# Output projection of a cross-attention block from fp16 parts instead of fp32r parts, with the residual scaled on ScalarE

**Profiler page.** How to read it: one execution, slowest core, us unless ns; L and a number is a source line. 1 busy time by engine, 2 the same in 40 slices (tenths; PEclk the granted TensorE clock), 3 DMA queues, 4 the chain that set the end, 5 groups by cost and what they waited for, 6 DMA issues and landing times. The chain is left out here.

```text
span 1083.8 us, 18315 instructions
## 1 busy us (share of the span) xinstructions
PE 1049.3 (97%) x6391; PEld 617.6 (57%) x6421; DVE 857.0 (79%) x1426; ACT 752.1 (69%) x905; POOL 532.3 (49%) x445
## 2 busy tenths in 40 slices
PE   8779999999999999999998899999999999999998
PEld 6646666767776667777754544444444444344444
DVE  5888989899888898777767778777777877777576
ACT  4577888888888888888777375666657564875550
POOL 5878877798777887677552000000000000386485
PEclk9989999999999999999999999999999999999999
DMA  7434667667655555652147356767673313899995
GB/s 248 137 98 122 186 186 186 194 184 207 172 164 175 169 176 159 189 152 74 68 153 231 108 205 223 253 213 262 214 245 96 112 25 97 343 415 426 425 398 223
DMA packets 121609, 214.40 MB, mean 198 GB/s; under 512 B 59056, under 2 KB 68144, under 8 KB 110384
## 3 DMA queue, kind: packets, MB, share of 16 engines
q1 hardware_dynamic: 118640, 184.41, 52.9%
q10 hardware_dynamic: 2880, 28.84, 6.4%
HBM read 134.26 MB, written 66.75 MB: 185 GB/s over the span
## 5 line engine op out<-in xcount | busy, mean ns | idle before, releaser
L1324 POOL TENSOR_TENSOR x<-x,c_y 128x512 f32<-128x512 f32 x32 | 53.8, 1714 | 365.9 <-DVE c_y L1368 348.6
L1096 ACT ACTIVATE e_sg<-e_G,x_gus 128x512 f32<-128x512 f32 x176 | 119.1, 685 | 114.5 <-PE e_G L1208 110.7
L961 PE MATMUL a_Q<-a_xT,wq 128*128 128x512 f32 x732 | 186.4, 403 | 1.2 <-DVE wq L663 1.2
L1168 DVE SCALAR_TENSOR_TENSOR h<-e_U,x_gus,e_sg 128x512 f32<-128x512 f32 x176 | 131.9, 749 | 69.8 <-PE e_U L1212 40.8
L504 POOL TENSOR_TENSOR a_pl<-a_pr,a_ph 77x1024 f16<-77x1024 f32 x60 | 129.0, 2150 | 113.4 <-DVE a_pl L730 73.7
L1208 PE MATMUL e_G<-e_cT,gu 128*128 128x512 bf16 x690 | 178.8, 379 | 0.7
L1212 PE MATMUL e_U<-e_cT,gu 128*128 128x512 bf16 x689 | 178.6, 379 | 0.7
L918 PE MATMUL a_O<-a_wo,a_aT 128*128 128x512 f32 x720 | 176.8, 395 | 0.6 <-POOL a_aT L494 0.6
L961 PEld LDWEIGHTS a_Q<-a_xT,wq 128*128 128x128 f32 x732 | 134.0, 190 | 47.6 <-issue 19.1
L569 ACT ACTIVATE a_pr<-a_S,a_ebias 77x2048 f32<-77x2048 f32 x64 | 125.9, 1967 | 45.3 <-PE a_S L941 43.6
L918 PEld LDWEIGHTS a_O<-a_wo,a_aT 128*128 128x128 f32 x720 | 133.4, 189 | 28.8 <-issue 3.3
(11 more groups left out here) (188 smaller groups left out, 1547.7 us busy)
## 6 DMA issues: line engine op xcount, KB each, us to landing
x<-x_d SPq DMA_DIRECT2D x24, 1024.0 KB, 6.3
h_d<-h SPq DMA_DIRECT2D x20, 1024.0 KB, 4.1
a_xr<-in_x SPq DMA_DIRECT2D x64, 256.0 KB, 3.5
a_xt<-in_xT SPq DMA_DIRECT2D x64, 256.0 KB, 3.8
x_d<-a_xr SPq DMA_DIRECT2D x64, 256.0 KB, 2.5
a_xs<-in_x SPq DMA_DIRECT2D x60, 256.0 KB, 3.8
h<-h_d ACTq DMA_DIRECT2D x10, 1536.0 KB, 24.5
h<-h_d ACTq DMA_DIRECT2D x10, 1280.0 KB, 27.7
```

Of the source, the lines that this page charges most:

```text
L961: mm = nc.tensor.matmul(q_bank(n.n)[:], wq[:, wp, j, P * n.g:P * (n.g + 1)], xT[:, n.par, xp, j], start=(ins == 0), stop=(ins == 3 * KT - 1))
L1096: nc.scalar.activation(sg[:, s], G[:, t % GU], ACT.Silu, scale=gus[:, t:t + 1]).then_inc(silued, 1)
L1168: nc.vector.scalar_tensor_tensor(out=h[:, place(u, p), t], in0=U[:, t % GU], scalar=gus[:, IT + t:IT + t + 1], in1=sg[:, s], op0=ALU.mult, ...
```

**Starting point.**

- median of 3 runs: 1085.98 us (1085.36 to 1088.84)
- the profiled execution: 1086.07 us, span 1083.8 us
- TensorE matmul busy: 1049.3 us (97%)
- VectorE busy: 857.0 us (79%)
- ScalarE busy: 752.1 us (69%)
- GpSimd busy: 532.3 us (49%)

**Reference program.**

```
# x: (4, 2048, 512), ctx: (4, 77, 512); Wq, Wo: 512 x 512, 16 heads of 32
x = x + attention(layernorm(x), ctx, ctx; Q, K, V all by Wq) @ Wo.T
y = layernorm(x)
xq = int8_fake_quant(y, one scale for the tensor)
h = silu(xq @ wg.T) * (xq @ wu.T)      # weights fake-quantized by row, inner width 1408
x = x + int8_fake_quant(h, one scale) @ wd.T
```

**Modification.**

`wo` and both parts of `aT` become fp16. So that the parts stay in fp16's range, everything is brought to one global scale `osc`: the largest magnitude of a partition of Wo times the scale `sv` of the values, its maximum over the partitions (through a TensorE transpose), times 2^-14. Wo is multiplied by `sv / osc` when it is cut in two, and the attention product no longer is multiplied by `sv`. ScalarE multiplies each residual tile `xr` by `1 / osc`, one slot ahead of its use, and the final sum is multiplied by `osc` in the instruction that also takes the maximum. Wo is measured by VectorE in slots -2 to 1 and cut in slots 3 to 7, the low part now by VectorE instead of GpSimd; before, it was cut by ScalarE and GpSimd in slots -1 to 3. The pads keep the other tiles where they were.

```diff
-        wo = sb("a_wo", [P, 2, KT, D], F32R)
+        wo = sb("a_wo", [P, 2, KT, D], F16)
+        wo32 = sb("a_wo32", [P, KT, D])
-        aT = sb("a_aT", [P, 2, 2, KT, TOK], F32R)
+        aT = sb("a_aT", [P, 2, 2, KT, TOK], F16)
...
 # sync: load_weight
-                    if w.i < 2:
-                        sp.wait_ge(wo_lo, KT)
-                    else:
+                    if w.i >= 2:
...
 # gpsimd
-                    if 0 <= k < KT:
-                        pool.wait_ge(wo_hi, k + 1)
-                        nc.gpsimd.tensor_tensor(wo[:, 1, k], wo32[:, k], wo[:, 0, k].bitcast(F32), ALU.subtract).then_inc(wo_lo, 1)
...
 # scalar
+                    if (n := at(k, -6)):
+                        if n.n == 0:
+                            act.wait_ge(statted, TT)
+                        act.wait_ge(xr_in[n.g], 16 * (n.block + 1))
+                        nc.scalar.activation(xr[:, n.g], xr[:, n.g], ACT.Copy, scale=ob[:, 0:1]).then_inc(xr_scaled, 1)
...
-                    if -1 <= k < KT - 1:
-                        act.wait_ge(w_in, 16)
-                        nc.scalar.activation(wo[:, 0, k + 1], wo32[:, k + 1], ACT.Copy).then_inc(wo_hi, 1)
+                    if 0 <= (j := k - WO_FROM) < KT:
+                        act.wait_ge(scales, 4)
+                        nc.scalar.activation(wo[:, 0, j], wo32[:, j], ACT.Copy, scale=ws[:, 0:1]).then_inc(wo_hi, 1)
...
 # vector
+                        nc.vector.tensor_tensor(wsv[:], wtop[:], sv[:], ALU.mult).then_inc(scales, 1)
+                    if k == WO_FROM:
+
+                        dve.wait_ge(pro_turned, 2)
+                        nc.vector.tensor_reduce(gtop[:], O[:, 0:P], AX.X, ALU.max).then_inc(scales, 1)
+                        dve.wait_ge(scales, 3)
+                        own.step(nc.vector.tensor_scalar(osc[:], gtop[:], 0.5 ** WO_BITS, 1.0e-30, ALU.mult, ALU.max))
+                        own.step(nc.vector.reciprocal(ob[:], osc[:]))
+                        nc.vector.tensor_tensor(ws[:], sv[:], ob[:], ALU.mult).then_inc(scales, 1)
+                    if 0 <= (j := k - WO_FROM - 1) < KT:
+                        dve.wait_ge(wo_hi, j + 1)
+                        nc.vector.scalar_tensor_tensor(out=wo[:, 1, j], in0=wo32[:, j], scalar=ws[:, 0:1], in1=wo[:, 0, j],
+                                                       op0=ALU.mult, op1=ALU.subtract).then_inc(wo_lo, 1)
...
-                        nc.vector.scalar_tensor_tensor(out=att[:], in0=A[:], scalar=sv[:, 0:1], in1=rcp[:],
-                                                       op0=ALU.mult, op1=ALU.mult).then_inc(att_rdy, 1)
+                        nc.vector.tensor_tensor(att[:], A[:], rcp[:], ALU.mult).then_inc(att_rdy, 1)
...
+                    if -2 <= k < KT - 2:
+                        if k == -2:
+                            dve.wait_ge(w_in, 16)
+                        own.step(nc.vector.tensor_reduce(wm[:, k + 2:k + 3], wo32[:, k + 2], AX.X, ALU.max, apply_absolute_value=True))
+                        if k == KT - 3:
+                            own.step(nc.vector.tensor_reduce(wtop[:], wm[:], AX.X, ALU.max))
...
-                        dve.wait_ge(xr_in[n.g], 16 * (n.block + 1))
+                        dve.wait_ge(xr_scaled, n.n + 1)
...
-                        nc.vector.tensor_tensor_reduce(t, projection(n), t, 1.0, -3.0e38, ALU.add, ALU.max,
+                        nc.vector.tensor_tensor_reduce(t, projection(n), t, osc[:, 0:1], -3.0e38, ALU.add, ALU.max,
...
 # tensor
+                    if b == 1:
+                        pe.wait_ge(scales, 3)
+                def turn_wo():
+
+                    pe.wait_ge(scales, 2)
+                    nc.tensor.transpose(O[:, 0:P], wsv[:].to_broadcast([P, P]), id32[:]).then_inc(pro_turned, 1)
+                    if k == V_SLOTS[0]:
+                        turn_wo()
```

More of the change, by code:

```diff
@@ L179 @@
 V_SLOTS = (2, 3, 4, 6)
+WO_FROM, WO_BITS = 3, 14
 SQ = 32
@@ L236, in attend @@
             ks = tmp("p_ks", [P, GROUPS, NK])
-        aT = sb("a_aT", [P, 2, 2, KT, TOK], F32R)
+        aT = sb("a_aT", [P, 2, 2, KT, TOK], F16)
+        sb("a_pad0", [P, D])
+        sb("a_pad", [P, 2048])
+        wm = sb("a_wm", [P, KT])
+        wtop, wsv, gtop, osc, ob, ws = (sb("a_" + n, [P, 1]) for n in ("wtop", "wsv", "gtop", "osc", "ob", "ws"))
+        sb("a_pad2", [P, 2 * KT * TOK - D - 2048 - KT - 6])
         pr = sb("a_pr", [KEYS, HG, TOK])
@@ L258, in attend @@
         esig = sb("a_esig", [P, 2])
-        with ExitStack() as pro:
-            wo32 = pro.enter_context(nc.sbuf_tensor("p_wo32", [P, KT, D], F32))
         wraw = sb("w_raw", [P, 2, D])
@@ L298, in attend @@
         xl_own, xr0_rdy, k32_rdy = sem("a_xl_own"), sem("a_xr0_rdy"), sem("a_k32_rdy")
-        ph_a, ph_b, pl_a, pl_b, v_hi, v_lo, iv_rdy, k_scaled, rt_rdy, own_p = (sem("a_" + n) for n in (
-            "ph_a", "ph_b", "pl_a", "pl_b", "v_hi", "v_lo", "iv_rdy", "k_scaled", "rt_rdy", "own_p"))
+        ph_a, ph_b, pl_a, pl_b, v_hi, v_lo, scales, k_scaled, rt_rdy, own_p = (sem("a_" + n) for n in (
+            "ph_a", "ph_b", "pl_a", "pl_b", "v_hi", "v_lo", "scales", "k_scaled", "rt_rdy", "own_p"))
         w_measured, w_scaled, w_coded, w_cast = (sem("w_" + n) for n in ("measured", "scaled", "coded", "cast"))
-        (w_in, c_in, wo_hi, wo_lo, consts, mx_zero, statted, r0_rdy, rs_rdy, rs_out, r_turned, rsb_rdy,
+        (w_in, c_in, wo_hi, wo_lo, consts, xr_scaled, statted, r0_rdy, rs_rdy, rs_out, r_turned, rsb_rdy,
          xT_h, xT_l, q_done, q_scaled, qT_h, qT_l, scored, m_scored, maxed, m_turned, mT_rdy, exped,
-         summed, valued, ln_done, rcp_rdy, att_rdy, aT_h, aT_l, projected, x1_rdy, mom_rdy, wsum, centred,
+         summed, valued, ln_done, rcp_rdy, att_rdy, aT_h, aT_l, projected, x1_rdy, mom_rdy, pro_turned, centred,
          wc_hi, wc_lo, own_d, own_a) = (sem("a_" + n) for n in (
-             "w_in", "c_in", "wo_hi", "wo_lo", "consts", "mx_zero", "statted", "r0_rdy", "rs_rdy", "rs_out", "r_turned", "rsb_rdy",
+             "w_in", "c_in", "wo_hi", "wo_lo", "consts", "xr_scaled", "statted", "r0_rdy", "rs_rdy", "rs_out", "r_turned", "rsb_rdy",
              "xT_h", "xT_l", "q_done", "q_scaled", "qT_h", "qT_l", "scored", "m_scored", "maxed", "m_turned", "mT_rdy", "exped",
-             "summed", "valued", "ln_done", "rcp_rdy", "att_rdy", "aT_h", "aT_l", "projected", "x1_rdy", "mom_rdy", "wsum", "centred",
+             "summed", "valued", "ln_done", "rcp_rdy", "att_rdy", "aT_h", "aT_l", "projected", "x1_rdy", "mom_rdy", "pro_turned", "centred",
              "wc_hi", "wc_lo", "own_d", "own_a"))
@@ L475, in _ @@
                 nc.gpsimd.memset(epsb[:], EPS).then_inc(consts, 1)
-                nc.gpsimd.memset(mx[:], 0.0).then_inc(mx_zero, 1)
+                nc.gpsimd.memset(mx[:], 0.0).then_inc(consts, 1)
                 nc.gpsimd.memset(ones[:], 1.0).then_inc(consts, 1)
@@ L493, in _ @@
                         pool.wait_ge(aT_h, n.n + 1)
-                        nc.gpsimd.tensor_tensor(aT[:, n.par, 1, n.g], att[:], aT[:, n.par, 0, n.g].bitcast(F32),
-                                                ALU.subtract).then_inc(aT_l, 1)
+                        nc.gpsimd.tensor_tensor(aT[:, n.par, 1, n.g], att[:], aT[:, n.par, 0, n.g], ALU.subtract).then_inc(aT_l, 1)
                     for n in [n for n in (at(k, 4), at(k, 3)) if n and (n.n <= 5) == (n.n == k + 4)]:
@@ L576, in _ @@
                     if k == V_SLOTS[0]:
-                        act.wait_ge(iv_rdy, 1)
+                        act.wait_ge(scales, 1)
                         nc.scalar.activation(ks[:], k32[:], ACT.Copy, scale=iv[:, 0:1]).then_inc(k_scaled, 1)
@@ L682, in _ @@
                     if k == -6:
-                        dve.wait_ge(wsum, 1)
+                        dve.wait_ge(pro_turned, 1)
                         for j in range(KT):
@@ L722, in _ @@
                         own.step(nc.vector.tensor_scalar(sv[:], kmax[:], 0.5 ** V_BITS, 1.0e-30, ALU.mult, ALU.max))
-                        nc.vector.reciprocal(iv[:], sv[:]).then_inc(iv_rdy, 1)
+                        nc.vector.reciprocal(iv[:], sv[:]).then_inc(scales, 1)
+                        nc.vector.tensor_tensor(wsv[:], wtop[:], sv[:], ALU.mult).then_inc(scales, 1)
[10 more added lines that the diff above has]
+                                                       op0=ALU.mult, op1=ALU.subtract).then_inc(wo_lo, 1)
                     if (n := at(k, -2)):
@@ L742, in _ @@
                         if n.n == 0:
-                            dve.wait_ge(mx_zero, 1)
+                            dve.wait_ge(consts, 3)
                         after(dve, m_turned, n.block)
@@ L760, in _ @@
                             dve.wait_ge(aT_h, STEPS)
-                            nc.vector.tensor_tensor(aT[:, done.par, 1, done.g], att[:], aT[:, done.par, 0, done.g].bitcast(F32),
-                                                    ALU.subtract).then_inc(aT_l, 1)
```

(5 more changed lines are left out.)

**Effect.** About level: a run takes 0.49% less time than it did.

| | before | after |
|---|---|---|
| median, 6 runs each | 1086.8 us (1085.36 to 1088.84) | 1081.56 us (1080.4 to 1083.05) |
| ratio of the times | | 0.9951 (95%: 0.9941 to 0.9962) |
| span of the profiled execution | 1083.8 us | 1079.1 us |

The change makes the kernel 0.5% faster: half of the 1% that was forecast, and inside the range. From about 600 us on the two traces run alike; the 4.7 us between the spans are all there when the last exponential of the attention stage starts (586.40 us before, 581.72 us after).

What follows compares the result with a forecast made beforehand. TensorE was taken to bound the attention stage: 13.7 us gained on the projection matmuls, less 3 us lost at the start, gave -11 us. Likeliest 1075 us, range 1070 to 1083.

Steps and rivals of the forecast that it cites:

- The step that failed: Attention stage, output projection: 12 matmuls fall from 236 to 216 ns each, 0.24 us a step, 13.7 us over about 57.
- The mechanism: Attention stage, 100 to 500 us: TensorE never waits, so the price of its instructions sets the time.
- the weight loads: Output projection: fp32r weight loads take 189 ns, against 98 ns in the down projection with bf16 operands.
- ScalarE's scaling: Attention steps: one more 128x512 scaling, starting 0.52 us apart, fits ScalarE's idle 0.21 + 0.93 us.
- strongest rival: Attention steps: half of ScalarE's extra 0.6 us, 0.3 over 57 steps, outweighs the gain; about 1092 us; slower given 0.05.
- The start: Start-up: measuring Wo (4 x 0.65 us), its low part (4 x 0.74), transpose round trip; 3 us taken as lost.

**Why the kernel gained half of what was forecast.**

**The main cause of the gain.** TensorE is busy for at least 99.49 of each 100 us from 100 to 500 us, and the 12 projection matmuls of a step start every 216 ns in fp16 where they started every 228 ns in fp32r. Over 51 steps, counted from the softmax's eighth exponential to its 59th (there is one in each step; from 113.17 to 547.81 us instead of 110.13 to 552.00), a step shrank from 8.664 to 8.522 us, by 0.142 us or 12 x 12 ns. With nothing changed but the two operands' types, a step took 8.527 us and the kernel 1078.97 us (ratio 0.9929, 0.9914 to 0.9944). The changed kernel has the same gain per step, loses 2.4 us (by the medians) to 3 us (by the trace) at its start, and takes 1081.56 us.

**The step that failed.** The forecast had the 12 matmuls at 236 ns each before and 216 after, 0.24 us a step, 13.7 us over 57 steps. The 236 ns were the 2.83 us from the first projection matmul to the next train's first, divided by 12. That stretch holds 12 pitches of 228 ns and a handover of 0.09 us, and the handover stayed. The comparison value, 216 ns, was busy time over count of the down projection. Its matmuls also start 216 ns apart, so that value held no such handover. With like taken against like, the trace of the kernel before alone gave (2.90 - 0.39) / 11 = 228 ns from a train of 2.90 us whose last matmul took 0.39; that is 0.14 us a step and 57 x 0.14 = 8.0 us. The mechanism was right; the term was 1.7 times too large (0.24 us a step against 0.142 measured).

The Trainium skill, page "TensorE: Matmul & The Clock Gate", section "Wait — 56ns, not 53.3ns?", has 215.7 ns from start to start of warm matmuls of 512 columns. The trace agrees for fp16: 216 ns.

**Why fp32r is slower is open.** The forecast set the weight loads (98 ns against 189) beside the pitch. With only 64 columns of weights loaded in the kernel before, a load took 134 ns instead of 188, the pitch was 230 ns, and the time stayed (ratio 1.0005). So the 12 ns do not shrink with the load's length in that range, and they may belong to the fp32r matmul itself or to its kind of load. No run parted those two, and none had an fp32r load as short as 98 ns.

The Trainium skill, page "TensorE: Matmul & The Clock Gate", section "Weight-path perf modes — Fast Weight Load (FWL) and DoubleRow", has the fast weight load engage for 128 weights of a type other than FP32. The trace fits that for the load, 98 ns in fp16 and 188 in fp32r, without showing which mode was on; shortening the fp32r load to 134 ns did not change the time.

**ScalarE's scaling was free, as forecast.** The forecast's strongest rival, 0.3 us lost to it in each step, did not come. The scaling takes 0.71 us a step, 0.1 us more than the plain copies beside it. Leaving it out changed a step from 8.522 to 8.523 us (the kernel took 1080.99 us, ratio 0.9940, with an interval that overlaps that of the whole change). It fills waits for the scores and the attention product, which total 49.3 us from 100 to 500 us without it and 22.6 us with it.

**The start cost about what was forecast.** The forecast took 3 us. The changed kernel is 3.04 us late at its eighth exponential, of which about 0.8 us was there before any changed instruction; the start scatters by about 1 us from one kernel's trace to another's. By the medians, the change of types alone gains 2.4 us more than the whole change, with intervals that just touch. So the account by the trace is 3.04 lost, 7.23 gained over 51 steps, 0.5 more gained in the last few: 4.7 us. That the 3 us came out is partly luck. The forecast put measuring Wo at 4 x 0.65 us and its low part at 4 x 0.74; no cost of the measuring could be shown, and the low part took nearly three times its price.

**Where in the start.** The strongest item is VectorE's forming of Wo's low part. Its four instructions read two operands from SBUF and take 0.75 to 3.18 us, 8.5 us in all instead of the 3.0 us that the forecast had. Without them the stretch from the fourth to the seventh exponential took 27.60 us instead of 29.15, as long as in the kernel before (27.52), and the kernel 1079.7 us (ratio 0.9935, 0.9912 to 0.9957, which overlaps that of the whole change). Leaving out the measuring of Wo (1081.03 us, ratio 0.9947) gave nothing back that can be told from scatter.

They are drawn out beside GpSimd's instructions. The 3.18 us instruction started during one of GpSimd's subtractions and ran over the next two. With the measuring of Wo left out, a VectorE product of only 128x4 elements took 3.85 us and ended within 0.01 us of the end of GpSimd's run. The Trainium skill, page "SBUF — State Buffer", section "SBUF: two separate sides", has VectorE instructions with two SBUF inputs and GpSimd ones that read SBUF contend for a shared pair of ports: the one that starts first holds it for its whole instruction, and the other waits. The trace agrees that the one waits for the other: the instruction of 3.18 us takes 0.75 us where it runs undisturbed. It also shows that the waiting one need not get the next turn: the 128x4 product waited through the rest of one GpSimd instruction and four more. No run took GpSimd's instructions away, so GpSimd as the cause is read from the traces and not tested.

**What to carry to other kernels.**

Take the price of a matmul from start to start within one train, and keep the handover to the next train as a term of its own; here the change of type shortened only the first. In steps that TensorE filled, 12 ns a matmul arrived in full at the end, and 0.71 us a step more on ScalarE, which had waits of its own, cost nothing. Work moved into the start-up, which is not yet in step, took more than its nominal time here: look at what the neighbour engine does then, and at which slot the first user needs the result. Moving the same four subtractions to GpSimd without that look left TensorE waiting 5.70 us and undid the whole gain.

**What the runs showed of the hardware that was not expected.**

- The fp32r matmuls of the output projection, 128x512, started every 228 to 230 ns, whether their weight load took 188 or 134 ns; fp16 ones started every 216 ns.
- A VectorE product of 128x4 elements in SBUF took 3.85 us beside five GpSimd instructions in a row, and 0.80 us in the changed kernel.
- One wait of 5.70 us on TensorE in front of a train of 12 fp16 matmuls cost a further 2.25 us, as the train ran in 5.01 us instead of 2.76 at the lower clock.
